# A graph kernel on Trainium2: each row gather waits until the gather two places ahead of it has landed

**Trace summary.** The page is one execution under the profiler, slowest core; times in us unless marked ns, Lnnn a source line. Parts: engine busy times, 40 slices in busy tenths (PEclk is TensorE's granted clock), DMA queues, the critical chain, the costliest instruction groups (busy, mean ns, idle before and its releaser), DMA issues.

```text
span 3528.6 us, 56408 instructions
## 1 busy us (share of the span) xinstructions
PE 2950.6 (84%) x17477; PEld 2191.8 (62%) x17477; DVE 1946.3 (55%) x3284; ACT 1527.0 (43%) x2341; POOL 1615.7 (46%) x1582
## 2 busy tenths in 40 slices
PE   3878888878788778878788888888799999999995
PEld 2555555555555555555555555555688888888885
DVE  5555555555555555555555555555678873335335
ACT  1434444444434444444444444444655554445442
POOL 6666666666666666666666666663000000000000
PEclk8877788887877887778888877878899999999998
DMA  5433443343434433334443443432323333333332
GB/s 178 109 97 104 108 109 107 106 109 107 106 105 105 109 108 107 105 105 109 107 106 106 109 107 106 108 107 75 104 106 117 139 125 122 128 134 135 123 128 92
DMA packets 201844, 394.77 MB, mean 112 GB/s; under 512 B 43068, under 2 KB 156519, under 8 KB 196183
## 3 DMA queue, kind: packets, MB, share of 16 engines
q1 hardware_dynamic: 149720, 277.89, 23.4%
q0 software_dynamic: 50176, 102.50, 12.6%
q10 hardware_dynamic: 1662, 10.71, 0.8%
HBM read 286.13 MB, written 104.80 MB: 111 GB/s over the span
## 4 chain that ended last, share of the span: by engine, by line
PE 55%; DVE 19%; another core or an unknown queue 15%; issue 8%; ACT 1%; POOL 1%; DVEq 0%; DMA 0%; ACTq 0%; POOLq 0%
PE psA L822 15%; PE psE L930 12%; PE psA L930 11%; DVE z L1079 8%; PE psE L792 6%; PE psS L806 5%; DVE work L1059 3%; DVE z L1071 3%; DVE onehot L1065 2%; PE psS L809 2%; POOL work L629 1%; DVE acc L1083 1%; PE psA L901 1%; PE psA L941 1%
## 5 line engine op out<-in xcount | busy, mean ns | idle before, releaser
L629 POOL DMA_INDIRECT work<-in_x_flat,idx x1568 | 1608.2, 1026 | 807.6 <-issue 422.3
L668 ACT ACTIVATE work<-psA 128x490 uint8 x1568 | 819.0, 579 | 1420.0 <-remote 831.9
L822 PE MATMUL psA<-z 128*128 128x490 bf16 x3136 | 1086.1, 477 | 107.5 <-issue 106.7
L1059 DVE TENSOR_TENSOR work<-psE,work 128x1024 f32<-128x1024 f32 x196 | 240.1, 1225 | 1075.4 <-remote 1045.0
L1079 DVE TENSOR_SCALAR z<-iota_c,key 128x980 bf16<-128x980 f16 x1568 | 681.3, 495 | 21.2 <-PE psA L822 0.5
L792 PEld LDWEIGHTS psE<-we,work 65*128 65x128 f32 x3136 | 521.2, 220 | 150.1 <-issue 92.5
L792 PE MATMUL psE<-we,work 65*128 65x128 f32 x3136 | 511.8, 301 | 29.4 <-issue 26.1
L822 PEld LDWEIGHTS psA<-z 128*128 128x128 bf16 x3136 | 242.8, 111 | 355.7 <-issue 299.7
L806 PE MATMUL psS<-onehot,work 128*128 128x72 f32 x3136 | 395.0, 278 | 73.3 <-issue 71.8
L930 PE MATMUL psE<-wide,halves 128*128 128x500 f32 (+1 forms) x2058 | 448.8, 376 | 5.6 <-ACT halves L745 5.4
L806 PEld LDWEIGHTS psS<-onehot,work 128*128 128x128 f32 x3136 | 375.6, 195 | 88.2 <-issue 86.4
(11 more groups left out here) (157 smaller groups left out, 1277.2 us busy)
## 6 DMA issues: line engine op xcount, KB each, us to landing
counts<-adjacency SPq DMA_DIRECT2D x36, 3062.5 KB, 9.8
adjacency<-work SPq DMA_DIRECT2D x784, 122.5 KB
work<-in_edge_cols SPq DMA_DIRECT2D x196, 256.0 KB
work<-in_x_flat,idx POOLq DMA_INDIRECT x1568
counts<-adjacency SPq DMA_DIRECT2D x3, 1531.2 KB, 6.1
acc<-in_x_cols ACTq DMA_DIRECT2D x1, 3136.0 KB, 22.9
xn<-in_x_rows ACTq DMA_DIRECT2D x1, 3136.0 KB, 30.3
x_spill<-xn SPq DMA_DIRECT2D x12, 256.0 KB, 2.3
```

Source lines behind the costliest of these rows:

```text
L629: gp.indirect_dma_start(gath[0:size(g), g % R, j, :], None, x_flat[:, :], bass.IndirectOffsetOnAxis(ap=idx[0:size(g), g, j:j + 1], axis=0) ...
L668: act.activation(full[:, p % SLOTS, HC * i:HC * i + HC], ring[:, bass.ds(at, HC)], ACT.Copy).then_inc(evac_ok, 1)
L822: mm = pe.matmul(ring[:, bass.ds(at, HC)], weights, hot[:, k % RB, HC * half:HC * half + HC], start=(k < 1), stop=True, skip_group_check=( ...
L1059: ve.tensor_tensor(gath[0:n, g % R, :, :], psE0[0:n, :, :], gath[0:n, g % R, :, :], ALU.add).then_inc(sum_ok, 1)
```

**Timings so far.**

| what | before |
|---|---|
| median of 3 runs | 3540.62 us (3533.81 to 3544.42) |
| the profiled execution: its own time, its span | 3530.44 us, 3528.6 us |
| busy: TensorE / VectorE / ScalarE / GpSimd | 84% / 55% / 43% / 46% |
| gathers (L629), 1,568 of them | 1608.2 us busy, 1026 ns mean, 24.6 to 2423.0 us |
| `add_rows` (L1059), 196 of them | 240.1 us busy, 1075.4 us idle ahead of them |
| DMA, mean over the span | 112 GB/s |

**Reference program.**

```python
def layer0(x, edge_feats, src, dst, ...):
    e = edge_feats @ W_e + b_e                       # 200,000 x 128
    m = relu(e + x[src])                             # the rows that are gathered
    agg = segment_sum(m, dst, num_segments=n)
    h = agg + (1.0 + eps) * x
    z = h @ W1 + b1
    z = (z - mean(z, 0)) * rsqrt(var(z, 0) + 1e-5) * gamma + beta
    return relu(z) @ W2 + b2

x = layernorm(x + layer0(...))
# then three graph convolutions with normalised degrees, and
x = layernorm(x + layer1(x, src, dst, ...))
```

**Change tried.** Ahead of each gather, from the third on, GpSimd waits until the gather two places ahead of it has landed. So that landings of single gathers can be told apart, each buffer has two semaphores, one for its even and one for its odd gathers, and `add_rows` waits for both.

```diff
-        rows_in = [sem(f"rows_in{i}") for i in range(R)]
+        rows_in = [[sem(f"rows_in{i}_{h}") for h in range(2)] for i in range(R)]
...
                 if g >= R:
                     gp.wait_ge(win_mm, g - R + 1)
                 for j in range(J):
+                    k = J * g + j - 2
+                    if k >= 0:
+                        gp.wait_ge(rows_in[k // J % R][k % 2], 16 * (J // 2 * (k // J // R) + k % J // 2 + 1))
                     gp.indirect_dma_start(gath[0:size(g), g % R, j, :], None, x_flat[:, :],
                                           bass.IndirectOffsetOnAxis(ap=idx[0:size(g), g, j:j + 1], axis=0)
-                                          ).then_inc(rows_in[g % R], 16)
+                                          ).then_inc(rows_in[g % R][j % 2], 16)
...
             def add_rows(g):
                 n = size(g)
-                ve.wait_ge(rows_in[g % R], 16 * J * (g // R + 1))
+                for h in range(2):
+                    ve.wait_ge(rows_in[g % R][h], 16 * (J // 2) * (g // R + 1))
                 ve.wait_ge(edge_mm, g + 1)
```

**Predicted.** Rows were taken to bound the gather stage: four pairs of 3.1 us make 12.4 us instead of 10.2 plus a 1.9 wait, about 0.3 us more a step, 60 us over 190 steps: 3600 us, 3370 to 3830 in 8 of 10 cases.

**Outcome.** Run time went up by 8.5%.

The kernel got slower: 3839.46 us (median of 4 runs, 3830.89 to 3847.66) against 3541.0 us for the kernel before (median of 4 runs, a fourth one added to the three above), a ratio of 1.0845 with a 95% interval from 1.0816 to 1.0875. The profiled execution took 3830.89 us.

A forecast was written before the change was run, and what follows sets the result against it.

The forecast's parts named there:

- a pair: Two gathers given by GpSimd under the new waits: 2.6 us plus about 0.3 restart, some 2.9, say 3.1 with DMA sharing.
- a landing of 2.6: A gather's time from start to releasing its group, read off one gather: started at 49.81 us, released at 52.41.
- a restart of 0.3: GpSimd's time to go on after a wait, put at about 0.3 us and added once per pair.
- company on the DMA engines: Adjacency stores sharing the DMA engines with the gathers, said to raise a pair from some 2.9 to 3.1 us.
- paced by rows: Gather stage: rows, not TensorE, set the pace; VectorE idles ahead of add_rows, 622.6 us over 111 groups by 1413.6 us.
- lag of two groups: By 1413.6 us GpSimd had given 113 groups and 111 were added, the 111th two groups after its gathers were given.
- some 10.2: GpSimd's eight gathers in a step of about 12.1 us: 8 x 1.03 busy plus 0.30 between them.
- the buffer wait: GpSimd's wait, before its next group, for window products of TensorE to free a buffer: 1.86 us, counted as 1.9.
- strongest way to a gain: Fewer gathers on their way end the two-group lag; four pairs of 2.7 us, 10.8 a step, about 3300 us for the kernel.

**Why the prediction was wrong.**

**The outcome and its cause.** The forecast was 3600 us, at most 3830; the kernel took 3839.46 us. It is slower because GpSimd may have only two gathers on their way, and a pair then takes 3.46 us from start to start, 13.9 us for a group's eight, where GpSimd gave them in 10.2 us and a step took some 12.2. With the wait moved from two places ahead to four, and four semaphores per buffer for it, the kernel took 3537.48 us, the time of before; with one place ahead it took 5826.85 us. So the limit costs the time, and not the waits as instructions. The two semaphores per buffer alone, without the waits, left it at 3534.34 us.

**The term that was mis-sized.** The forecast put a pair at 3.1 us: a landing of 2.6, a restart of 0.3, and 0.2 for company on the DMA engines. For one gather on its way landing and restart were nearly right: each gather took 3.01 us there, a landing of 2.6 us in the median and 2.67 on average and a restart of 0.34. Too small was the allowance for company: with two on their way the pair took 3.46 us, so a step 13.9 us instead of 12.4, and 1.5 us over 190 steps are 285 us, more than the miss of 239 us (the step before was 12.24 us and not 12.1, and the last `add_rows` starts 2.6 us after the last gather instead of 18.3).

What grew above all is the landing. In the chain of work of the kernel after each landing is one that GpSimd, giving in order, waited out; from 200 to 2600 us they take 3.10 us on average (2.22 to 5.42), 0.43 us above the 2.67 with one on its way, where the pair's 3.46 us are 0.45 above the 3.01. A landing that is waited out is often the longer of two, but waited out or not, those that the trace kept whole (446 of the 1,440 gathers of groups 9 to 188) took 3.04 us on average. The restart was mostly 0.26 us, and 0.76 at a group's first gather, in both kernels. The forecast laid the company on the adjacency's stores, and that was not borne out: with three quarters of their bytes left out from step 80 on, the pair was 0.07 us shorter there than ahead of it, and in the kernel after, with whole stores throughout, 0.05 us. Whether the second gather or another transfer lengthens the landings stays open.

The Trainium skill's "DMA: Bandwidth & Descriptors" (section "Anatomy of one DMA — SWDGE (gpsimd) path") gives a transfer of GpSimd's as about 2.0 us and its bytes over 436 GB/s: an estimate of 2.15 us for the 64 KB of a gather. The trace agrees nearly: with one gather on its way it took 2.3 us at least and 2.6 in the median from start to landing.

**The reading that failed: "paced by rows".** The forecast took VectorE's wait ahead of `add_rows`, which the profile puts down to no engine of the core ("remote"), for a wait for rows, because a group was added two groups after its gathers were given. They had landed long before. In the trace's semaphore events the buffer of the group that VectorE took at 1413.36 us had its last landing at 1389.4 us; what rose just ahead of VectorE's start, at 1413.27 us, was the counter of the edge products. This is the timeline of the kernel before, the last of those products:

```profile
1406.87 1.05 PE L792 MATMUL psE<-we,work 65*128 65x128 f32 x8
```

The counter rose 5.3 us after that row's end, and over the stage the lag was 5.0 us in the median (each rise taken from the last recorded end ahead of it). With seven of eight gathers left out it was 0.01 us in the median, the profile named the edge products as the releaser, and the kernel took 2911.25 us; with half of them left out the median was 0.09 us and the kernel took 2964.65 us. So the lag of two groups was a fully landed reserve that VectorE could not yet use, and "rows are late" was the wrong lesson from a count that was right.

The Trainium skill's "Perfetto Trace Analysis" (section "Summary: the profiler window per engine type") says that a TensorE row ends at an estimated end. The trace fits that for the kernel before, where the counter rose 5.0 us after that end; in the kernel with one gather of eight the two lay 0.01 us apart. Whether the products ended later than their rows say, or were only told late, these rows do not separate.

**What did pace the step before.** GpSimd's eight gathers, 10.2 us, and a wait of 1.9 us for a free buffer, whose counter too rose late: at 1413.49 us, where TensorE's row ended at 1411.27. From 200 to 2300 us, 158 of the 170 rises that the trace kept of the edge products' counter fell into this pause of GpSimd's, which is a sixth of the step, 1.4 us (median) after the group's last gather had been given. So the step came to the time of giving and a pause in which the counters rose. GpSimd's giving was already a little longer than TensorE's busy time of 9.9 us, and the forecast had it ("some 10.2"). Stretching that strand, as the change does, could only pay if the buffer wait went and four pairs stayed below 12.1 us. The first came true: the buffer wait fell from about 1.9 us a group to 6.4 us in all, and the two groups of lag went too. The forecast's strongest way to a gain had both, with pairs of 2.7 us and some 3300 us for the kernel. The second did not come true: below 12.1 us a pair may take 3.0 us at most, and it took 3.46.

**What to carry to other kernels.**

A limit of n transfers on their way is a limit of the rate: n in one landing and restart (here 3.01 us for one, 3.46 us for two). Compare it with the pace that the issuing engine has without it (1.28 us a gather here), and leave room for landings that are longer than the median; here four on their way cost nothing and two cost 8.45%; three were not tried. Before a wait that the profile calls "remote" is blamed on data that come late, look at every semaphore that the instruction waits for; leaving out most of the transfers tells in one run whether they set the pace, though not in which way.

**What the runs showed of the hardware.**

While GpSimd gave eight gathers a group back to back, the counters of TensorE's products rose late: 5.0 us in the median behind the recorded end for the edge products, against 0.09 us with four gathers a group and 0.01 us with one. With at most two gathers on their way the median was 0.01 us, too, and one in ten came 3.0 us late or more (of the 121 rises in 196 that the trace kept). TensorE itself can be held up: early in the kernel before, GpSimd gave 40 gathers without a pause, until 81.7 us, and matmuls of 0.28 us of one window started 2.1 us apart (74.00, 76.10, 78.20, 80.30 us). VectorE then waited 27.07 us, until 86.18 us, and went on when the counter of the edge products had risen at 86.08. Whether the giving or the moving of the rows does it was not tried.

TensorE's granted clock went down as its idle time went up: 0.965 of full speed on average with one gather of eight (TensorE busy 90% of the span), 0.854 before (84%), 0.829 after (79%) and 0.706 with one gather on its way at a time (55%). Each is an average over stretches at two levels, 0.5 and 1.0 of full speed (1.2 and 2.4 GHz).
